# Layer 2 of a four-layer stack: experts' weight loads issued in the projection stage, one up and one down product per 16 steps, direct key products for 64 steps, and block products moved by batch

**Trace summary.** The page is one execution under the profiler, slowest core; times in us unless marked ns, Lnnn a source line. Parts: engine busy times, 40 slices in busy tenths (PEclk is TensorE's granted clock), DMA queues, the critical chain, the costliest instruction groups (busy, mean ns, idle before and its releaser), DMA issues. The chain is left out here.

```text
span 925.1 us, 13709 instructions; the slowest of 8 cores (912.4 to 925.1 us)
## 1 busy us (share of the span) xinstructions
PE 724.3 (78%) x4312; PEld 439.0 (47%) x4312; DVE 539.8 (58%) x2120; ACT 368.9 (40%) x952; POOL 117.9 (13%) x225
## 2 busy tenths in 40 slices
PE   1599799999589999146687786876846899995996
PEld 0344346666355567113255454444613556654564
DVE  4867256665436775457345777758954557621643
ACT  2245356555345663224223242332213346563221
POOL 0100024334203342141000000000013000000000
PEclk9999799999795999558567878677586769995999
DMA  4320576000200000140401313133002700000000
GB/s 124 82 61 0 114 116 183 1 1 1 55 1 1 1 1 1 50 139 1 75 30 17 89 40 80 46 16 105 16 16 65 204 1 2 2 1 1 1 1 12
DMA packets 45063, 40.60 MB, mean 44 GB/s; under 512 B 15888, under 2 KB 36784, under 8 KB 44864
## 3 DMA queue, kind: packets, MB, share of 16 engines
q1 hardware_dynamic: 44992, 39.74, 18.0%
HBM read 38.04 MB, written 6.92 MB: 49 GB/s over the span
## 5 line engine op out<-in xcount | busy, mean ns | idle before, releaser
L1747 DVE TENSOR_TENSOR_SCAN d_results<-l_terms,l_bounds 128x81 f32<-128x81 f32 (+9 forms) x256 | 80.2, 313 | 30.4 <-DMA d_gram<-grams 25.8
L889 POOL TENSOR_SCALAR a_probs<-a_probs,a_rinv 128x512 f32<-128x512 f32 (+3 forms) x128 | 76.6, 612 | 145.5 <-DVE a_rinv L1075 145.5
L1759 DVE TENSOR_TENSOR l_terms<-d_gram,d_results 128x6 f32<-128x6 f32 (+9 forms) x525 | 74.1, 194 | 0.0
L931 PE MATMUL ps<-a_KT,a_QT 64*128 64x512 f32 (+3 forms) x256 | 69.1, 600 | 2.2 <-ACT a_probs L1002 1.0
L942 PEld LDWEIGHTS ps<-ident,a_probs 128*128 128x128 f32 x416 | 45.6, 144 | 43.8 <-POOL a_probs L889 38.8
L942 PE MATMUL ps<-ident,a_probs 128*128 128x128 f32 x416 | 62.0, 289 | 4.5 <-ACT a_PT L1015 3.2
L1910 PE MATMUL ps<-l_w,d_hT 128*128 128x128 f32 x256 | 63.8, 380 | 1.9 <-ACT d_weighted L2005 1.9
L1062 DVE TENSOR_REDUCE a_top<-ps 128x1 f32<-128x512 f32 x64 | 41.3, 686 | 36.9 <-PE ps L931 36.9
L955 PE MATMUL ps<-a_PT,a_V 128*64 128x128 f32 x832 | 61.3, 286 | 0.0
L1002 ACT ACTIVATE a_probs<-ps,a_top 128x512 f32<-128x512 f32 x64 | 43.4, 683 | 41.1 <-DVE a_top L1062 41.1
L2718 ACT ACTIVATE a_PT<-ps 128x512 f32<-128x512 f32 (+1 forms) x96 | 45.4, 528 | 34.9 <-PE ps L2562 22.7
(11 more groups left out here) (436 smaller groups left out, 1474.5 us busy)
## 6 DMA issues: line engine op xcount, KB each, us to landing
d_gram<-grams SPq DMA_DIRECT2D x30, 336.0 KB, 3.7
copies<-table SPq DMA_DIRECT2D x1, 5120.0 KB, 34.1
bias<-copies SPq DMA_DIRECT2D x4, 1024.0 KB, 11.8
l_w<-in_L_ffn_W_dram SPq DMA_DIRECT2D x16, 256.0 KB, 4.8
bias<-in_all_latents_dram SPq DMA_DIRECT2D x8, 256.0 KB, 5.2
l_wg<-in_L_ffn_wg_dram SPq DMA_DIRECT2D x8, 192.0 KB, 5.2
l_wu<-in_L_ffn_wu_dram SPq DMA_DIRECT2D x8, 192.0 KB, 5.0
l_wd<-in_L_ffn_wd_dram SPq DMA_DIRECT2D x8, 192.0 KB, 5.2
```

The lines of the kernel that those rows point to most:

```text
L889: nc.gpsimd.tensor_scalar(probs[:, n % PROBS, 0:width], probs[:, n % PROBS, 0:width], rinv[:, n:n + 1], 1.0, ALU.mult, ALU.mult).then_inc( ...
L931: nc.tensor.matmul(c.ps[n % S_BANKS][:, 0:a.keys(m) * P], queries, keys, start=True, stop=True).then_inc(scored, 1)
L1747: return nc.vector.tensor_tensor_scan(line(results, p % (2 * PAIR)), line(terms, term_at(p)), line(bounds, bound_at(p)), 0.0, ALU.subtract ...
L1759: return nc.vector.tensor_tensor(to, coefs, both(p).unsqueeze(2).unsqueeze(3).broadcast_to([P, 2, n, 3]), ALU.mult)
```

**Timings so far.**

| what | value |
|---|---|
| time, median of 3 runs | 925.74 us (923.54 to 968.31) |
| profiled execution, slowest of 8 cores | 926.89 us |
| span of the slowest core (core 1) | 925.1 us (others 912.4 to 921.5) |
| mean granted TensorE clock of that core | 0.834 |
| TensorE busy | 724.3 us (78%) |
| VectorE busy | 539.8 us (58%) |
| ScalarE busy | 368.9 us (40%) |
| GpSimd busy | 117.9 us (13%) |

**Reference program.**

```
def step(state, qkv):                 # 512 times, 16 heads of 8 x 8
    q_t, k_t, v_t = qkv               # q and k have unit length
    v_old = jnp.einsum('bhd,bhde->bhe', k_t, state)
    delta = jnp.clip(v_t - v_old, -CLAMP, CLAMP)
    update = jnp.clip(BETA * k_t[..., :, None] * delta[..., None, :], -CLAMP, CLAMP)
    state = state + update
    m = jnp.max(jnp.abs(state), axis=(-2, -1), keepdims=True)
    state = jnp.where(m > STATE_CAP, state * 0.9, state)
    o = jnp.clip(jnp.einsum('bhij,bhj->bhi', state, q_t), -CLAMP, CLAMP)
    return (state, o)
...
# experts: gate less a threshold, kept where it is not negative, and normed
h = jax.nn.gelu(jnp.einsum('td,edf->etf', x, W1) + b1[:, None, :])     # 8 experts, 512 wide
eo = jnp.einsum('etf,efd->etd', h, W2) + b2[:, None, :]
out = jnp.einsum('te,etd->td', w, eo)
```

**Patch.** The 17 loads of the experts' weights move from the routing stage's SyncE block to a SyncE block of the projection stage. In the projection GpSimd waits for VectorE's first three operations, and clears a smaller part of the terms; ScalarE has a square root ahead of its first wait and a Gelu behind its last square root, each on one column. In the recurrence the direct key products serve four chunks, and VectorE makes their outer products; block 0's products are made in chunks 0 and 1, those of blocks 2 and 3 one chunk earlier in the block, and block 0's first four chunks are no longer written to DRAM. After two ups in chunk 0, each chunk has one up; each chunk from the fifth has one down in three parts, and four downs stand after the last chunk. The sums of six experts are spread over the chunks. Fillers start one couple later in a group.

```diff
...
                     sp.dma_start(bias_of[j * E:(j + 1) * E, j, :], w["L2_ffn_b2"]).then_inc(placed, 16)
-
-                for dst, src in ahead:
-                    sp.dma_start(dst, src).then_inc(c.delta_in.experts_loaded, 16)
...
 RING = 4
-EARLY = 2
+EARLY = 4
 GROUP_STEPS = 64
...
-def delta_project(nc, c, k):
+def delta_project(nc, c, k, ahead):
...
         with nc.Block() as block:
+            @block.sync
+            def _(sp):
+                for dst, src in ahead:
+                    sp.dma_start(dst, src).then_inc(c.delta_in.experts_loaded, 16)
+
             @block.gpsimd
...
+                pool.wait_ge(dve_done, 3)
                 lane_of = c.ident[:].rearrange("p (h d) -> p d h", d=DN).unsqueeze(3)
...
                 nc.gpsimd.memset(bounds[:], OPEN).then_inc(cleared, 1)
-                nc.gpsimd.memset(terms[:], 0.0).then_inc(cleared, 1)
-                pool.wait_ge(cleared, 2)
+                nc.gpsimd.memset(terms[:, :, :, CUT:], 0.0).then_inc(cleared, 1)
+
+                def rows_of(part, t):
+
+                    return part[:, t:t + 1] if t < LAG else part[:, t::PAIR]
+
+                for t in range(LAG + PAIR):
+                    at = BASE - 2 * sources(t) - 1
+                    nc.gpsimd.memset(rows_of(terms, t)[:, :, 1:3, 0:at + 1], 0.0).then_inc(cleared, 1)
+                pool.wait_ge(cleared, 2 + LAG + PAIR)
                 nc.gpsimd.memset(bounds[:, :, 0, BASE:], CLAMP).then_inc(opened, 1)
...
             def _(act):
+                nc.scalar.activation(warm[:, 0:1], c.ones[:, 0:1], ACT.Sqrt)
                 act.wait_ge(loaded, 16 * n_loads)
...
                 nc.scalar.activation(length[:, 1, :], c.ps[4][:], ACT.Sqrt).then_inc(rooted, 1)
+                nc.scalar.activation(warm[:, 1:2], c.ones[:, 0:1], ACT.Gelu_apprx_tanh)
                 act.wait_ge(key_turned, 1)
...
-            last = 2 * (m + 1) if m < 4 else m + 6
-            first = 0 if m == 0 else 2 * m if m <= 4 else m + 5
-            return range(min(first, ups), min(last, ups))
+            return range(0 if m == 0 else m + 1, min(m + 2, ups))
...
-            if m < 3:
-                return range(0)
-            return range(2 * (m - 3), 2 * (m - 2)) if m < 6 else range(m, m + 1)
-
-        def split_down(m):
-
-            return downs_of(m) if m > 6 else range(0)
+            return range(m - 4, m - 3) if 4 <= m < CHUNKS else range(m - 4, downs) if m == CHUNKS else range(0)
...
-            return c.ps[sum_bank if n < 10 and n % 2 else 0]
+            return c.ps[sum_bank if n == 1 else 0]
...
             b, i = divmod(m, PER_BLOCK)
-            return [(b + 1, range(2 * (i - 2), 2 * (i - 1)))] if b + 1 < blocks and 2 <= i <= 5 else []
+            if m < 2:
+                return [(0, range(4 * m + x, 4 * m + x + 2)) for x in (0, 2)]
+            x = i - (2 if b == 0 else 1)
+            return [(b + 1, range(2 * x, 2 * x + 2))] if b + 1 < blocks and 0 <= x < 4 else []
...
-            return weighted[:, u % 2].rearrange("p q d -> p (q d)")[:, 0:PAIR * wide]
+            return weighted[:, u % KEPT_EXPERTS].rearrange("p q d -> p (q d)")[:, 0:PAIR * wide]
...
-            return [e for e, at in enumerate((6, 9, 14, 17)) if at == m]
+            return [e for e, at in enumerate((13, 14, 21, 22, 29, 30)) if at == m]
...
                         sp.wait_ge(gram_copied, fill_number(b, fills))
-                        for w in range(b * PER_BLOCK, (b + 1) * PER_BLOCK):
+                        for w in range(max(b * PER_BLOCK, EARLY), (b + 1) * PER_BLOCK):
                             at = w % PER_BLOCK
...
                             ).then_inc(written, 16)
-                        sp.wait_ge(written, 16 * PER_BLOCK * (b + 1))
+                        sp.wait_ge(written, 16 * (PER_BLOCK * (b + 1) - EARLY))
                     if m >= RING:
...
+                def make_outer(u):
+
+                    m, h = divmod(u, 2)
+                    if u >= KEPT_EXPERTS:
+                        dve.wait_ge(gram_made, u + 1 - KEPT_EXPERTS)
+                    rows = slice(m * CHUNK + h * PAIR, m * CHUNK + (h + 1) * PAIR)
+                    nc.vector.tensor_tensor(
+                        outer(u).rearrange("p (s t) -> p s t", t=wide), k.key[:, rows].unsqueeze(2).broadcast_to([P, PAIR, wide]),
+                        k.key3[:, m * PAIR:m * PAIR + WIDE, :].rearrange("p n c -> p (n c)").unsqueeze(1)
+                        .broadcast_to([P, PAIR, wide]), ALU.mult).then_inc(outer_ready, 1)
+
+                make_outer(0)
+                make_outer(1)
                 nc.vector.tensor_reduce(own_head[:], k.of_head[:].rearrange("p (r j) -> p j r", j=H // 4), AX,
...
                 chain.mark(nc.vector.memset(one[:], 1.0))
+                make_outer(2)
+                make_outer(3)
                 for m in range(CHUNKS):
                     group = m // PER_GROUP - 1
-                    n_filler = (PAIR - 1) * (m % PER_GROUP) - (m % PER_GROUP > 0)
+                    n_filler = (PAIR - 1) * (m % PER_GROUP) - 2 * (m % PER_GROUP > 0)
                     for i in range(PAIR):
...
                                                     ALU.mult).then_inc(masked, 1)
-                        elif group >= 0 and not (i == 0 and m % PER_GROUP == 0):
+                        elif m == 0 and i + KEPT_EXPERTS < halves:
+                            make_outer(i + KEPT_EXPERTS)
+                        elif group >= 0 and not (i < 2 and m % PER_GROUP == 0):
                             if n_filler == 0:
...
-            @block.gpsimd
-            def _(pool):
-                for u in range(halves):
...
-                    nc.gpsimd.tensor_tensor(
...
             @block.tensor
...
                     pe.wait_ge(outer_ready, u + 1)
-                    nc.tensor.matmul(c.ps[fill_banks[u]][:, 0:PAIR * wide], k.minus_beta[:], outer(u), start=True,
+                    if u >= 4:
+                        pe.wait_ge(gram_copied, u - 3)
+                    nc.tensor.matmul(c.ps[fill_banks[u % 4]][:, 0:PAIR * wide], k.minus_beta[:], outer(u), start=True,
                                      stop=True).then_inc(gram_made, 1)
                 pe.wait_ge(masked_keys, 4)
-                for n in range(0, fills, 4):
-                    fill(0, range(n, n + 4))
                 pe.wait_ge(c.delta_in.experts_loaded, 16 * k.n_expert_loads)
-                pe.wait_ge(gram_copied, fill_number(0, fills))
+                pe.wait_ge(gram_copied, halves)
...
                                          k.start3[:, targets, :].rearrange("p n c -> p (n c)"), start=True, stop=False)
-                    for n in split_down(m):
+                    for n in downs_of(m):
                         down(n, (0,))
...
                                          turned_delta[rows, :], start=True, stop=True).then_inc(gathered, 1)
-                    for n in split_down(m):
+                    for n in downs_of(m):
                         down(n, (1,))
...
                     for n in downs_of(m):
-                        down(n, (2, 3) if n in split_down(m) else range(f_tiles))
+                        down(n, (2, 3))
                     for n in ups_of(m):
...
                         if n >= 2:
-                            pe.wait_ge(gelued, n - 1 if n < 10 else n)
+                            pe.wait_ge(gelued, n)
                         nc.tensor.matmul(up_bank(n)[:], k.w1[:, e, f * P:(f + 1) * P], c.xnT[:, 0, :], start=True,
...
                         add_up(e)
-                for e in range(KEPT_EXPERTS, E):
+                for n in downs_of(CHUNKS):
+                    down(n, range(f_tiles))
+                for e in range(E - 2, E):
                     add_up(e)
...
                     number, cols = fill_number(b, n), BLOCK_COLUMNS
-                    bank = c.ps[fill_banks[n % 4 if b == 0 else n % 2]]
+                    bank = c.ps[fill_banks[n % 2]]
                     act.wait_ge(gram_made, number + 1)
                     if b > 0 and n == 0:
-                        act.wait_ge(written, 16 * PER_BLOCK * b)
+                        act.wait_ge(written, 16 * (PER_BLOCK * b - EARLY))
                     nc.scalar.activation(block_gram[:, heads_of(n):heads_of(n) + 2, 0:cols],
...
                     copy_half(j)
-                for n in range(fills):
-                    copy_fill(0, n)
+                for u in range(H // 4, halves):
+                    copy_half(u)
                 for m in range(CHUNKS + 1):
...
                         for n in downs_of(m - 1):
+                            scale(n)
+                        for n in downs_of(m):
                             scale(n)
...
-        threshold_routing(nc, c, w, k.weight, ahead=weights)
-        delta_project(nc, c, k)
+        threshold_routing(nc, c, w, k.weight)
+        delta_project(nc, c, k, ahead=weights)
```

(13 more changed lines are left out.)

**Estimate beforehand.** VectorE was taken to carry the recurrence's chain, busy only 41.41 of 58.00 us, otherwise waiting mostly for TensorE's gathered state. 7 + 3 + 20 + 15 + 8 - 5 = 48 us off 925.7 gives 878, 8 in 10 between 860 and 899.

**Effect.** Change in run time: -2.8%.

The changed kernel takes 901.25 us (median of 4, 900.03 to 903.58), and the kernel before, run beside it, 929.17 us (median of 4, 923.54 to 968.31): ratio 0.9722, 95% interval 0.9655 to 0.9789. In some executions one die runs at a lower clock and takes longer; ratios with an interval leave these out, and so differ a little from the quotient of the medians. The kernel is faster by 2.8%, some 26 us, where 48 us were forecast, and its time lies above the forecast range of 860 to 899 us. The profiled execution took 900.57 us; its slowest core is now core 5, with a span of 897.6 us and a mean granted clock of 0.848.

What follows compares the result with a forecast made beforehand.

Steps and rivals of the forecast that it cites:

- The weight issues off routing's end, 7 us: Routing to projection: SyncE's 17 weight loads, issued beside the projection's work, no longer delay routing's close; 7 us off.
- The 128x128 copy of the head mask freed of GpSimd's fills, 3 us in the projection: Projection: the 7.82 us copy falls well under 1 us once GpSimd waits; later operations meet the fills, so 3 us off.
- One up and one down product of the experts per chunk, in place of two in the early chunks, free 20 us of the wait for the gathered state: Recurrence: even ups and downs, with direct products for two more chunks, remove some 20 of VectorE's 41.4 us wait.
- its slower case: Recurrence: half of 32 chunks at clock 0.50, 31 us more against 10 saved ahead, 947 us; slower given 0.01.
- Earlier fills and direct products, 15 us of the wait for the transfer: Recurrence: earlier fills take 15 of 25.8 us off the key products' transfer wait; faster chunks leave less time per block.
- Later fillers, 8 us of the wait for deltas: Recurrence: fillers starting one step later take 8 of 9.7 us off VectorE's wait for deltas.
- Outer products on VectorE and four downs at the end, 5 us against: Recurrence: VectorE's eight outer products cost about 2 us, four downs left after the last chunk 3 us.

**Why the prediction was right in direction and wrong in size.**

The change took some 26 us off, where 48 were forecast. The main cause of the gain: VectorE's wait for the transfer of the key products fell from 19.6 to 5.4 us (means of the eight cores, here as below), and the stages ahead of the recurrence became 10.4 us shorter. The main cause of the shortfall: VectorE's wait for the state that TensorE gathers after each chunk of 16 steps, which was to lose 20 us, stayed (41.0 to 42.0 us). Half of it hangs on the order of ScalarE's work, which the change left as it was: with nothing but that order turned round the wait was 21.5 us.

- *The weight issues off routing's end, 7 us.* Right: VectorE's idle time ahead of the projection fell from 8.1 to 0.8 us in the mean of the cores. SyncE still takes 15 us to issue the 17 loads, but beside other work.
- *The 128x128 copy of the head mask freed of GpSimd's fills, 3 us in the projection.* Right in size: the copy took 0.23 us for 7.82, and VectorE met GpSimd later instead (a 128x128 operation took 2.27 us on the profiled core, 0.26 before); to the first scan the stage is 3.1 us shorter, of which the copy's part was not separated from that of the smaller clearing and of ScalarE's two early functions. The Trainium skill (SBUF — State Buffer, section "Who interferes with whom") says that VectorE in a 2-port mode and GpSimd compete for one pair of ports: the first to issue holds it for its whole instruction, and the other "fully blocks". The 7.82 against 0.23 us agree with such a block; that the copy runs in that mode no run here shows. Put into the kernel before alone, all that lies ahead of the recurrence took it to 0.9905 of its time (0.9873 to 0.9936), 9 us.
- *One up and one down product of the experts per chunk, in place of two in the early chunks, free 20 us of the wait for the gathered state.* This step failed. The profile named TensorE as what ended the wait, and the bunched ups and downs of the first eight chunks were taken for the reason. Those chunks held only 24.2 us of the 41, and hold 22.0 now. Chunks 3 to 7 did lose 5.7 us and chunk 1 lost 2.1, but chunk 2, where VectorE had waited 5.7 us for the transfer before, gained 5.6. The change moved block 0's products into chunks 0 and 1, and on the profiled core TensorE is at them from 441.58 us on and turns the deltas for chunk 2's state only at 447.43. The forecast had put that at nothing. In chunks 9 to 22 the wait grew by 2.6. With the ups and downs alone put back to their old places the whole wait was 44.6 us against 42.0, so evening out was worth 2.6 us there, and 5.2 of recurrence in all.
- *What TensorE itself waited for.* This the forecast did not ask. ScalarE copied a chunk's block products before it took out the deltas, so that in every chunk with such products (a fill) TensorE's work, the copy and the deltas stood in one row, and TensorE then waited up to 1.3 us (20 times, 20.4 us in all before the change, 20.5 after, on the profiled cores). With nothing but the copies of chunks 2 and later put behind the deltas, the wait for the gathered state fell from 42.0 to 21.5 us and the recurrence from 210.5 to 189.2; the kernel came to 0.9533 of the kernel before (0.9476 to 0.9589). Chunk 3 of core 5 shows the order alone: with a granted clock of 0.50 both times it fell from 7.72 to 6.43 us. The clock of the recurrence's second quarter rose too, from 0.70 to 0.87, and what that gave was not separated. The shorter chunks gave back 5.7 us in the wait for the transfer (5.4 to 11.1).
- *The clock.* The forecast held a granted clock of 0.50 against the change only in its slower case. It read 0.50 for the early chunks from one stretch, 441 to 448 us, which lies wholly inside chunk 1 of that core (437.63 to 456.91); chunks 3 to 7 ran at 0.65 to 0.86 before the change. The lighter early chunks did run at a lower clock: 0.63 in the first quarter of the recurrence and 0.70 in the second, where the kernel before had 0.68 and 0.79. One unread product per chunk in TensorE's gap brought the second quarter to 0.91 and the recurrence from 210.5 to 199.7 us, with the wait for the gathered state at 33.4. So the clock was part of the missing 20 us. The Trainium skill (TensorE: Matmul & The Clock Gate, "What's actually happening") says that "the default state is throttled, and activity releases the throttle"; the second quarter agrees. The first does not: with the extra product it stayed at 0.62.
- *Earlier fills and direct products, 15 us of the wait for the transfer.* Right in size: 19.6 to 5.4 us, 14.2 less. There is some luck in it: the forecast started from the 25.8 us of one core, on which the wait fell by 21.1, and the 5.7 us won at chunk 2 came back there as a wait for the state. What is left is mostly at chunk 8 (7.94 of the 8.3 us on the profiled core), whose block keeps its fills in chunks 2 to 5.
- *Later fillers, 8 us of the wait for deltas.* This failed too: 8.0 to 5.9 us, and the later start did not do it, as with that start and the old places of ups and downs the wait was 9.0. With the deltas ahead of the copies 0.6 us is left, so this wait hung on the same order of ScalarE's work.
- *Outer products on VectorE and four downs at the end, 5 us against.* Mis-sized: chunk 0 takes 5.47 us for 4.30, and from the last scan's start to VectorE's first product of the output it is 9.55 us as before, so 1.2 us in all.

Term by term the traces give 7.3 + 3.1 - 1.0 + 14.2 + 2.1 - 1.2 = 24.5 us, beside some 26 timed. Chunks 1 and 2 stay open: behind two pairs of fills each, they wait 5.30 and 5.86 us for the gathered state in the changed kernel, and 5.30 and 5.87 with the deltas ahead, where the copies in chunks 0 and 1 were not moved. What moving these would give was not tried.

**What to carry to other kernels.**

The engine that ends a wait need not be the reason for it: follow the chain one engine further, to what that engine was itself waiting for, and in which program order its supplier works. Where side work shares an engine with the chain, try it behind the chain's next short operation; here that took 20.5 us off a wait that spreading the side work over the chunks changed by 2.6 us. Read a wait by place as well as by its sum: one that goes can come back a few operations later under another name, as the transfer's 5.7 us at chunk 2 did as a wait for the state. When work is taken off TensorE, look in the trace for what a lower granted clock takes back.

**What the runs showed of the hardware that was not expected.**

- One VectorE copy of 128x128 lasted through three GpSimd fills in a row (403.65 us to 411.47, 7.82 us; the third fill ended at 411.38); it did not get in between them. GpSimd in the kernel before, core 1:

```profile
403.30 1.04 POOL L1473 COPY p_spread<-ident 128x1024 f32<-128x1024 f32 x1 [22.44 <-SPq L1468]
404.27 0.95 POOL L1475 MEMSET l_gather<- 128x1024 f32 x1
405.16 1.69 POOL L1476 MEMSET l_bounds<- 128x1914 f32 x1
406.79 4.59 POOL L1477 MEMSET l_terms<- 128x5394 f32 x1
```

- More work made TensorE faster: 256 columns more in each chunk, read by nobody, took 10.8 us off the recurrence (210.5 to 199.7), as the granted clock of the second quarter rose from 0.70 to 0.91.
- In the first quarter the same product did not help: with it TensorE was busy 7.26 of 7.72 us in chunk 3 and 8.73 of 8.81 us in chunk 5, and the granted clock there was still 0.50.
